# Reordering the first eight token tiles of a two-layer recurrent kernel: the normalization's product on GpSimd, later loads, transposes inside the matmul units

### What is the reference?

```python
xn = layernorm(x)                       # (8, 2048, 1024), over features
z = sigmoid(xn @ Wz.T + bz); ht = xn @ Wh.T + bh
s = scan(h_t = (1 - z_t) * h_{t-1} + z_t * ht_t)      # over tokens
g = silu((silu(xn @ wg.T / 127) * (xn @ wu.T / 127)) @ wd.T / 127)   # wg, wu: (3072, 1024) int32
x = x + s * g
xn = layernorm(x)
q, k, v = split(xn @ Wqkv.T); s = softmax(q @ k.T / 32) @ v
g = silu(sigmoid(xr @ Wr.T) * (relu(xk @ Wk.T) ** 2 @ Wv.T))   # xr, xk: mixes of xn with its predecessor token
x = x + s * g
```

### What was edited?

- The product -mean*root of a tile (`nb`), the bias of ScalarE's normalization, is computed on GpSimd right behind the root, not on VectorE.
- x of tiles 0 to 3 is loaded first; tiles 4 and 5 after the root of tile 1, tiles 6 and 7 and the two small constants after the root of tile 2.
- Weight pair 2 is issued behind tile 1's root, pair 3 behind tile 3's, pair 4 behind tile 5's.
- VectorE copies tiles 1 and 3 from PSUM; the copy of tile 1 stands behind the statistics of tile 3, that of tile 3 ahead of the statistics of tile 4.
- The idle matmuls (`keep_warm`) are 16, 8 and 10 instead of 10, 10 and 12.
- Transposes 4, 6 and 7 stand between the gate and the up matmuls of units 1, 2 and 3 (counted from 0), transpose 5 behind unit 1.

```diff
         xk_load(0)
         i_tok = dma(SYN, ident[:], identd, i_sem)
-        for i in range(1, 8):
+        for i in range(1, 4):
             xk_load(i)
-        c_tok = dma(SYN, CB[:, 0:32], cb, c_sem)
-        c_tok = dma(SYN, ones[:], onesd, c_sem)
...
         def ln0_rstd(i, n=1):
...
+            if n == 1:
+                POOL.after(t)
+                nb_tok[i] = POOL.did(nc.gpsimd.tensor_scalar(MV[:, 48 + i:49 + i], MV[:, i * 2:i * 2 + 1],
+                                                             MV[:, 32 + i:33 + i], -1.0, ALU.mult, ALU.mult))
...
         def ln0_norm(i, act=False):
...
-            DVE.after(ln0_tok[i], xnb_free[i % 4])
             if act:
-                t = DVE.did(ve.scalar_tensor_tensor(nb, mean, -1.0, rstd, ALU.mult, ALU.mult))
-                ACT.after(t, xnb_free[i % 4])
+                ACT.after(nb_tok[i], xnb_free[i % 4])
                 t = ACT.did(se.activation(xb, x_tile(i), AF.Identity, scale=rstd, bias=nb))
             else:
+                DVE.after(ln0_tok[i], xnb_free[i % 4])
                 t = DVE.did(ve.tensor_scalar(xb, x_tile(i), mean, rstd, ALU.subtract, ALU.mult))
...
-        def ln0_transpose(i, dve=False):
+        def ln0_transpose(i, dve=False, copy=True):
...
+            tr_tok[i] = (b, t)
+            if copy:
+                ln0_copy(i, dve)
+
+        def ln0_copy(i, dve=False):
+            b, t = tr_tok[i]
...
         ln0_rstd(0)
         POOL.after(xk_tok[1])
         w_pair()
+        ln0_norm(0, True)
+        ln0_transpose(0)
+        keep_warm(16)
         ln0_stats(1)
         ln0_rstd(1)
-        ln0_norm(0, True)
+        SYN.after(ln0_tok[1])
+        xk_load(4)
+        xk_load(5)
+        w_pair()
+        ln0_norm(1, True)
+        ln0_transpose(1, True, False)
+        keep_warm(8)
         ln0_stats(2)
         ln0_rstd(2)
-        w_pair()
-        ln0_norm(1, True)
-        ln0_transpose(0)
-        keep_warm(10)
+        SYN.after(ln0_tok[2])
+        xk_load(6)
+        xk_load(7)
+        c_tok = dma(SYN, CB[:, 0:32], cb, c_sem)
+        c_tok = dma(SYN, ones[:], onesd, c_sem)
+        ln0_norm(2, True)
+        ln0_transpose(2)
         ln0_stats(3)
         ln0_rstd(3)
         w_pair()
-        ln0_norm(2, True)
-        ln0_transpose(1)
+        ln0_copy(1, True)
+        ln0_norm(3)
+        ln0_transpose(3, True)
         keep_warm(10)
-        ln0_norm(3)
         ln0_stats(4)
         ln0_rstd(4)
-        w_pair()
-        ln0_transpose(2)
-        ln0_transpose(3, True)
-        keep_warm(12)
+        ln0_norm(4, True)
         ln0_stats(5)
         ln0_rstd(5)
-        ln0_norm(4, True)
-        ln0_stats(6)
-        ln0_rstd(6)
+        w_pair()
 
         def span1_a():
             ln0_norm(5, True)
+            ln0_stats(6)
+            ln0_rstd(6)
+
+        def span1_b():
+            ln0_transpose(5)
+            ln0_norm(6, True)
             ln0_stats(7)
             ln0_rstd(7)
-            ln0_transpose(4)
-            ln0_norm(6, True)
-
-        def span1_b():
-            ln0_norm(7)
-            ln0_transpose(5)
-            ln0_transpose(6)
-
-        early0 = [span1_a, span1_b, lambda: ln0_transpose(7, True), lambda: None]
+
+        early0 = [span1_a, span1_b, lambda: ln0_norm(7), lambda: None]
+        early0_mid = [None, lambda: ln0_transpose(4), lambda: ln0_transpose(6), lambda: ln0_transpose(7, True)]
...
-        def gate_up(h, m, s, k):
+        def gate_up(h, m, s, k, mid=None):
...
+            if mid:
+                mid()
```

More of the change, by code:

```diff
@@ L236, in build_program @@
         xfree = {}
+        nb_tok, tr_tok = {}, {}
         def ln0_stats(i):
@@ L597, in build_program @@
                 first = h == 0 and n < 8
-                mm = gate_up(h, m, s, k)
+                mm = gate_up(h, m, s, k, early0_mid[n] if first and n < 4 else None)
                 if first and n < 4:
```

### Where does the old version spend its time?

One profiled execution on the slowest core, in us unless ns is written; L12 is line 12 of the kernel. 1 busy time (PEld: TensorE's weight loads), 2 busy tenths in 40 slices (PEclk: granted clock), 3 DMA queues, 4 the chain that ended last, 5 costly groups with the idle time before them and its releaser, 6 DMA issues.

```text
span 1172.2 us, 15354 instructions; the slowest of 8 cores (1170.6 to 1172.2 us)
## 1 busy us (share of the span) xinstructions
PE 1152.0 (98%) x5480; PEld 529.7 (45%) x5480; DVE 551.2 (47%) x707; ACT 259.5 (22%) x323; POOL 131.0 (11%) x241
## 2 busy tenths in 40 slices
PE   4999999999999999999999999999999999999998
PEld 3444444444444444444444444444444444444444
DVE  5255111555656663225566884011134445555565
ACT  4222211122123111112212733533110110110110
POOL 3112111111111111111011122220000000000000
PEclk9999999999999999999999999999999999999999
DMA  9885844655664865545553589994000105355756
GB/s 214 208 138 96 193 74 71 106 110 100 110 114 69 164 129 74 81 88 97 112 107 55 89 123 154 159 149 117 1 18 19 37 19 115 77 125 114 137 122 176
DMA packets 88074, 124.82 MB, mean 106 GB/s; under 512 B 39744, under 2 KB 44096, under 8 KB 88000
## 3 DMA queue, kind: packets, MB, share of 16 engines
q0 software_dynamic: 31104, 65.03, 36.7%
q1 hardware_dynamic: 56896, 58.81, 20.0%
HBM read 159.47 MB, written 20.97 MB: 154 GB/s over the span
## 4 chain that ended last, share of the span: by engine, by line
PE 97%; DVE 1%; DMA 1%; ACT 1%; issue 0%; POOL 0%; SPq 0%; DVEq 0%; ACTq 0%; POOLq 0%
PE PS L156 96%; DMA S<-xtok 1%; PE PS L276 0%; ACT S L265 0%; DVE S L160 0%; DVE BN L242 0%; DVE BN L243 0%; DVE S L874 0%; POOL MV L253 0%; ACT S L286 0%; POOL S L127 0%; PE PS L843 0%; PE PS L842 0%; DVE MV L245 0%; DVE S L267 0%
## 5 line engine op out<-in xcount | busy, mean ns | idle before, releaser
L156 PE MATMUL PS<-S 128*128 128x512 bf16 x5264 | 1136.5, 378 | 2.3 <-DVE S L283 1.3
L156 PEld LDWEIGHTS PS<-S 128*128 128x128 bf16 x5264 | 513.8, 98 | 615.2 <-issue 3.7
L160 DVE TENSOR_TENSOR S<-S,PS 128x512 bf16<-128x512 bf16 x96 | 66.0, 688 | 183.6 <-PE PS L156 170.8
L369 ACT ACTIVATE S<-PS 128x512 bf16<-128x512 f32 x96 | 57.3, 597 | 244.5 <-PE PS L156 209.4
L814 ACT ACTIVATE S<-PS,CB 128x2048 bf16<-128x2048 f32 x16 | 31.5, 1967 | 225.0 <-DVE CB L812 206.0
L160 DVE TENSOR_TENSOR S<-S 128x512 f32<-128x512 f32 (+2 forms) x60 | 62.9, 1048 | 6.5 <-DVE S L532 0.3
L810 DVE TENSOR_REDUCE CB<-PS 128x1 f32<-128x1024 f32 x32 | 39.2, 1225 | 55.3 <-PE PS L843 33.4
L711 DVE SCALAR_TENSOR_TENSOR S<-S,PS 128x1024 f32<-128x1024 f32 x16 | 19.5, 1221 | 84.2 <-PE PS L156 83.9
L432 ACT ACTIVATE S<-PS 128x512 bf16<-128x512 f32 x32 | 19.1, 597 | 173.2 <-PE PS L156 173.2
L127 POOL DMA_DIRECT2D S<-wg x48 | 27.9, 581 | 257.3 <-PE PS L156 229.0
L761 DVE CAST S<-PS 128x512 bf16<-128x512 f32 x32 | 22.1, 692 | 47.2 <-PE PS L156 46.1
(11 more groups left out here) (73 smaller groups left out, 411.1 us busy)
## 6 DMA issues: line engine op xcount, KB each, us to landing
S<-wg POOLq DMA_DIRECT2D x48, 256.0 KB, 5.7
S<-wu POOLq DMA_DIRECT2D x48, 256.0 KB, 6.4
S<-wd POOLq DMA_DIRECT2D x16, 768.0 KB, 8.1
S<-xtok SPq DMA_DIRECT2D x16, 512.0 KB, 10.4
S<-xt SPq DMA_DIRECT2D x16, 512.0 KB, 16.0
x1s<-S SPq DMA_DIRECT2D x16, 512.0 KB, 3.2
S<-x1s SPq DMA_DIRECT2D x32, 256.0 KB, 5.7
out<-S SPq DMA_DIRECT2D x31, 256.0 KB, 3.8
```

The source lines that it names most:

```text
L156: ins = te.matmul(dst, l, r, start=(i == 0), stop=(i == n - 1))
L160: return DVE.did(ve.tensor_mul(o, a, b))
L369: at = ACT.did(se.activation(sil, ps(bg), AF.Silu, scale=1.0 / 127.0))
```

### How long did it take before?

| | |
|---|---|
| median of 3 runs | 1174.21 us (lowest 1173.62) |
| profiled execution, its own time | 1173.38 us |
| its span, slowest core | 1172.2 us (all cores 1170.6 to 1172.2) |
| TensorE busy | 1152.0 us, 98% |
| VectorE, ScalarE, GpSimd busy | 551.2, 259.5, 131.0 us |
| granted TensorE clock, first 60 us | 1.00 in every stretch |
| share of DMA time, 7 to 30 us | 0.96 to 1.05 in every stretch |
| statistics of one tile, VectorE | about 1.6 us (0.69 + 0.68 + 0.21, overlapping a little) |
| root of one tile, GpSimd | 0.23 to 0.25 + 0.58 us, about 1.0 with the gaps |
| issue of one pair of weights, GpSimd | about 1.3 us |
| normalization of one tile | ScalarE 1.24 us, VectorE 0.81 us |
| eight transposes | 1.01 us at first, 0.61 us later |
| copy of a transposed tile | ScalarE 1.02 us, VectorE 0.69 us |
| a unit's 16 matmuls | 3.62 to 3.68 us |

### Did it help?

New time over old: 1.0018, so close to no change.

The changed kernel takes 1176.19 us (median of 20 runs, lowest 1175.01) against 1174.11 us (median of 20 runs): ratio 1.0018, 95% interval 1.001 to 1.0025. It is slower by 2 us; 3 us faster had been forecast. The profiled execution took 1176.81 us, its cores from 1171.2 to 1175.1 us. Executions differ by about 1 us, and the profiled one of before (1173.38) lies under its median, that of after over it; so the two traces stand 3 us apart where the medians stand 2 apart. Some executions of every kernel run with the cores of one die, or of both, at a lower clock and take over 1200 us; ratios, intervals and means of several executions leave them out.

The account below looks back on a forecast made before the run. The prediction took TensorE to bound the kernel, busy for 1152.0 of 1172.2 us. It summed 1174.2 - 2.2 (start) - 1.1 (hole) = 1170.9, likeliest 1171.0 us, 8 in 10 between 1169.2 and 1173.6.

Parts of the forecast that it names:

- Step one, the start: Ahead of the first gate matmul (20.75 us): statistics no longer waiting for GpSimd were to bring it at 18.5, 2.2 us earlier.
- GpSimd's chain: At the start: weight pairs 1 and 2 and the roots of tiles 1 to 3 set the pace, ending at 16.3 us.
- The three hand-overs: Between tile 3's root and the first gate matmul, counted beside normalize 0.8, transpose 0.6 and copy 0.7; put at 0.1 us.
- Step two, the hole: At 29.94 us, where transposes 5 and 6 wait 1.14 us for ScalarE's normalization: transposes between gate and up products win 1.1 us.
- Step three, "the transfers keep up": Weight loads: pair 4, issued at 21.35 us before, was thought in time for TensorE at about 30.7 (gate) and 33 (up).
- The strongest counter-case in the prediction: Pair 4 and x of tiles 4 to 7 crowd the queues, pair 4's gate half lands 5 us late: 1175.5 us.

### Why was the prediction wrong?

Forecast were 1171.0 us, with 2.2 us won at the start and 1.1 us at a hole near 30 us. Measured were 1176.19 us, against 1174.11. (A unit is a gate and an up product of eight matmuls each, counted from 0; units 0 to 3 use weight pairs 1 to 4, unit 8 uses pair 5. The mean span is that of the eight cores over all executions, against the kernel before on the same chip.)

**The main cause of the measured loss is that the change makes three things late in the first 35 us, and that each hides what undoing another would give: the loads, TensorE's clock, and the normalization of tile 6.**

- The loads: x of tiles 4 to 7 is asked for only behind the roots of tiles 1 and 2, and weight pair 4 only behind the root of tile 5. The DMA engines, saturated from 7 to 30 us in the kernel before, were busy for a mean share of 0.77 from 10 to 15 us (0.99 before), and pair 4 went out at 26.1 us on the mean of the cores instead of 20.2, at 25.5 even with x loaded early.
- The clock: with the idle matmuls moved, TensorE stood still for longer ahead of its transposes, and the eight cores had the full clock for their gate and up products only from somewhere between 20.4 and 23.0 us on, six of them behind their first gate matmul; in the kernel before, the six cores that have clock records had it from 14.9 to 18.0 us on. Slow first matmuls and hand-overs are 1.02 us of the traces' 2.20.
- The normalization of tile 6 stands behind the copy of tile 5 on ScalarE, which holds transpose 6 for 0.93 us where x comes early.

With x loaded early and pair 4 behind tile 4's root, the kernel took 1175.21 us beside 1174.76 of the kernel before, ratio 1.0009 (1.0 to 1.0018) instead of 1.0018 (1.001 to 1.0025), but its cores' mean span stayed 0.76 us above. With TensorE kept busy ahead of the first unit as well, 1175.16 beside 1174.95, ratio 1.0004 (0.9994 to 1.0014), the mean span 0.44 us above (0.22 either way). With tile 6 normalized ahead of transpose 5 on top of that, 1175.15 beside 1174.76, ratio again 1.0004, and the mean span 0.22 us below (0.15 either way): the loss of the mean core (0.79 us with nothing undone, 0.17 either way, against the kernel before on other chips) is gone, clear of noise. Undone one at a time they gave nothing back: x early alone left 1.0016, more idle matmuls alone 1.0019, and pair 4 moved forward alone, to right behind pair 3, made 1.0029. The intervals of the ratios overlap; that the three together cover the loss is shown by the mean spans. How much each of them carries stays open: pair 4 back at its old place alone, and tile 6 first alone, were not run.

**Step one, the start, failed twice.** The first gate matmul was to come at 18.5 us on the slowest core, 2.2 us earlier, and came at 20.77 (20.75 before); on the mean of the cores at 20.19 instead of 19.66.

- First the term itself was mis-sized, by 2.27 us on the slowest core. GpSimd's chain was put at an end of tile 3's root by 16.3 us; that root ended at 17.34, the largest part being pair 2's issue, which first waits 0.54 us behind tile 1's product and took 1.7 us with that wait instead of 1.3. From that root to the first gate matmul 2.2 us were put and 3.43 came. The transposes were counted at 0.6 us for a tile; those of tiles 2 and 3 took 1.86 us together, because TensorE, having stood still for 2.13 us ahead of transpose 1 and 1.30 ahead of these, was at its lower clock; in the kernel before the two took 1.33, and with more idle matmuls they took 1.30 again. The sum had no term for the idle matmuls that the change moves. The three hand-overs, put at 0.1 us, took about 0.6. That GpSimd's chain sets the start is shown: with pair 2's issue taken out of it the start came 1.0 us earlier.
- Then, an earlier start is worth little. In the kernel before, seven of the eight cores began by 19.94 us, and six of them waited again, 0.3 to 1.0 us, for the up weight of unit 0, which let them go at 21.7 to 22.2. The core that was read, the slowest at 20.75 us, came late enough to find it landed, so its trace did not show the limit. Core 1 of the kernel before, in order of time:

```profile
19.14 1.89 PE L156 MATMUL PS<-S 128*128 128x512 bf16 x8 [1.33 <-DVE S L283]
...
21.72 1.89 PE L156 MATMUL PS<-S 128*128 128x512 bf16 x8 [0.69 <-DMA S<-wu]
```

The runs repeat it. With more idle matmuls the first unit began 0.53 us earlier, and the waits for transfers grew by 1.13 us; with pair 2 issued late it began 1.0 us earlier, and they grew by 2.5 us, there for the late pair itself; with x of tiles 4 to 7 early and more idle matmuls a core that began at 18.85 us waited until 22.00 for the up weight. With x and pair 4 early and the start at 20.37 us on the mean, the waits for transfers were 0.40 us, and with more idle matmuls and the start at 19.92 they were 1.87. So the first weights' landing, for unit 0 near 22 us, takes back most of an earlier start.

**Step two, the hole, was not won.** Putting each transposition between a gate and an up product was to save 1.1 us, the wait read in the row at 29.94 us; that row is transpose 6 alone, not 5 and 6, and the mean core had 0.85 us there. After the change ScalarE got the copy of tile 5 ahead of the normalization of tile 6, with only one gate product of time between transposes 5 and 6: in the run with x of tiles 4 to 7 loaded early TensorE waits 0.93 us there on all eight cores, and 0.27 more for tile 7. The old wait for ScalarE was 0.85 us on the mean, the new ones for ScalarE and VectorE 1.08, and 1.20 in that run. Normalizing tile 6 first took the 0.93 us away on seven cores and took the mean span from 0.44 us above the kernel before to 0.22 below, but did not move the time measurably (1.0004 with and without, both with x and pair 4 early and more idle matmuls).

**Step three, "the transfers keep up", failed, but not at the load it looked at.** It asked when TensorE would want pair 4, and not what else is late when x and pair 4 are. Pair 4 went out 5.9 us later on the mean, because tile 5's root stands ahead of it (5.3 us later even with x early), and TensorE still never waited for it. It waited for pair 3, whose gate weight travels beside the late x (0.56 us on the mean, none with x early), and for pair 5, loaded while x of tiles 8 to 15 travels, which itself stands behind the landing of pair 4 (0.48 us on the mean against 0.18 before; 0.56 with x early, 0.14 with pair 4 behind tile 4's root as well, and 0.46 again with more idle matmuls on top). The strongest counter-case in the prediction, pair 4 landing 5 us late at 1175.5 us, is near to the measured time by luck: that wait did not occur. A late weight can cost more than its wait. Core 1 of the changed kernel waited 2.11 us for the gate weight of unit 2 (pair 3), and the eight matmuls behind it took 3.54 us instead of 1.89. In order of time:

```profile
30.65 3.54 PE L156 MATMUL PS<-S 128*128 128x512 bf16 x8 [2.11 <-DMA S<-wg]
```

The stretch from 30 to 34 us of that core, busy times of the engines and then the granted clock, the DMA share and GB/s:

```profile
30.00:34.00 4.00, 3.35 (x8) 1.17 (x9) 0.90 (x3) 1.26 (x2) 1.11 (x4) 0.58 0.83 131
```

The granted clock is 0.58 on the mean of that stretch: it fell to the lower level (1.2 of 2.4 GHz) at 30.62 us, after the wait, and stayed there to 34.03. The Trainium skill, "TensorE: Matmul & The Clock Gate", Part 1, says that the array's clock is gated to half rate by how busy the engine has been lately; this trace agrees (eight matmuls in 3.54 us behind a wait of 2.11 us, 1.89 us elsewhere).

What held of the prediction: the change acts only on the first 60 us, and whatever is won or lost there goes to the end undiminished: from the load that is issued when the tenth unit ends, every core of every profiled execution needed 1112.5 to 1113.0 us.

### What carries over to other kernels?

Ahead of speeding up what releases the first matmul, ask what the second and third operand would be waiting for, and ask it on every core: the slowest core in a trace may be the only one on which the next limit is hidden. A load moved behind a computed value inherits the whole chain of that value; where the DMA engines are saturated, an idle stretch of theirs can be paid for later, at a load that nobody moved. Undo the parts of a reordering in combination, since here no part that was undone alone gave anything back. And take the mean of the cores beside the slowest one: here its interval was some 0.2 us where that of the time was 1 us, and it moved where the time did not.

### What was not expected of the hardware?

```profile
20.00:23.00 3.00, 2.95 (x8) 1.05 (x9) 2.69 (x6) 0.00 (x0) 1.01 (x3) 1.00 1.05 199
23.00:26.00 3.00, 3.00 (x15) 1.37 (x14) 0.86 (x2) 2.61 (x3) 1.74 (x5) 1.00 1.00 245
```

On core 0, where the records begin at 14.09 us, the same slow stretch is seen as such: the clock falls to the lower level at 17.50 us, after TensorE had stood still for 0.95 and 1.84 us ahead of its transposes, and rises at 20.91.

```profile
17.50:20.80 3.30, 3.25 (x28) 2.71 (x27) 1.80 (x4) 1.02 (x1) 1.16 (x2) 0.50 1.07 237
21.00:24.00 3.00, 3.00 (x15) 1.27 (x13) 2.10 (x5) 0.59 (x1) 1.24 (x4) 1.00 1.09 202
```
